# The ramp of a fused attention kernel: small copies ahead of GpSimd's products, TensorE run on empty margins, image 0's projection ahead of image 1's queries

### Which function is being tuned?

```python
x_ln = layernorm(x, ln_g, ln_b)                 # per token
q = x_ln @ wq + bq                              # also read as an image
o = gelu(depthwise_conv7x7_stride2(q_image) + dw_b)
offsets = conv1x1(o)                            # 256 positions with 2 coordinates
interp = bilinear_sample(x, refs + tanh(offsets))
k = v = interp @ wv + bv
attn = softmax((q @ mq_w + mq_b) @ (k @ mk_w + mk_b).T)   # 8 heads, 1024 x 256
z = attn @ (v @ mv_w + mv_b) @ mo_w + mo_b + x
out = gelu(layernorm(z) @ mlp_w + mlp_b) + z
# second layer: attention over a 2x2-pooled map of out, added to out with weight sigma
```

### Which lines change?

- On VectorE, `setup_orders` (two copies of 21 partitions) runs ahead of the first drains of the query image, and GpSimd's two products that make `conv_w` wait for those copies. The shift of the first half of image 0's norm comes behind the statistics of the second half.
- TensorE starts with 16 matmuls on the zeroed margins tile `qpad`, written to `ps_t` and read by nobody, in place of 8 transposes of `wq` behind the first weights. `turn_weights(wq)` comes behind the first half of the query image.
- `sampled(0, 0)` and `sampled(0, 1)` stand together on VectorE; one part of image 1's query image moves ahead of them, and the second group of image 0's later queries moves behind the keys, on TensorE, ScalarE and VectorE.
- In slot 7 of image 0, the projection `z` of its first half and the residual on VectorE run ahead of image 1's second queries.

```diff
--- before.py
+++ after.py
@@ -129,8 +129,8 @@
 
     order = [("qimg", 0, cb, jp) for jp in range(2) for cb in range(CB)]
     order += [("qh", 0, 0, 0)] + [("conv", 0, cb) for cb in range(CB)] + [("off", 0), ("qh", 0, 0, 1)]
-    order += [("qimg", 1, 1, jp) for jp in range(2)] + [("qh", 0, 1, hg) for hg in range(NHG)]
-    order += [("qimg", 1, 0, 0), ("kh", 0), ("qimg", 1, 0, 1), ("conv", 1, conv_halves(1)[0])]
+    order += [("qimg", 1, 1, jp) for jp in range(2)] + [("qimg", 1, 0, 0), ("qh", 0, 1, 0), ("kh", 0)]
+    order += [("qh", 0, 1, 1), ("qimg", 1, 0, 1), ("conv", 1, conv_halves(1)[0])]
     for b, s in slots():
         n, m, mm = b + 1, b - 1, b - 2
         cur, post, fin = b < B, 0 <= m < B, 0 <= mm < B
@@ -161,6 +161,8 @@
             order += [("conv", n, conv_halves(n)[1])]
         if s == 6:
             order += [("tp", m, 1), ("g", m, 1)] * post
+        if s == 7 and b == 0:
+            order += [("z", b, 0, jp) for jp in range(2)]
         if in_front(b, s, "qh1"):
             order += [("qh", n, 1, hg) for hg in range(NHG)]
         if s == 7:
@@ -181,7 +183,7 @@
             order += [("yt", m, 1, kt) for kt in range(CB)] * post
         if in_front(b, s, "kh"):
             order += [("kh", n)]
-        if s == 7:
+        if s == 7 and b:
             order += [("z", b, 0, jp) for jp in range(2)]
     m, mm = B - 1, B - 2
     order += [("mxt", m, UNITS - 1)] + [("znt", m, 0, kt) for kt in range(CB)]
@@ -669,10 +671,10 @@
 
             def keep_clock():
 
-                for _ in range(2):
-                    for nt in range(2):
-                        for kt in range(2):
-                            pe.transpose(ps_t[:, nt, kt * P:(kt + 1) * P], wq[:, kt, nt * P:(nt + 1) * P], ident)
+                pe.wait_ge(setup_pool, P_QPAD)
+                empty = qpad[:].rearrange("p q r x -> p (q r x)")
+                for n in range(16):
+                    pe.matmul(ps_t[:, 2 * (n % 2), :], empty[:, 0:P], empty[:, P:P + S_], start=True, stop=True)
 
             def multiply_weights(wt, m, ps):
                 for kt in range(2):
@@ -1013,8 +1015,13 @@
                 if s == 7 and post:
                     max_rows1(m)
                     project_g(m)
+                if s == 7 and b == 0:
+                    for_rest.wait(pe)
+                    project(b, 0, 0)
                 if cur:
                     scores(b, s, 1)
+                if s == 7 and b == 0:
+                    project(b, 0, 1)
                 if s == 0 and b == 0:
                     conv(n, conv_halves(n)[0], STEPS_OF_1[1])
                 if unit_of(b, s, 2):
@@ -1045,20 +1052,19 @@
                     keys(n)
                 if s == 6 and post:
                     scores1(m, 1)
-                if s == 7:
-                    if b == 0:
-                        for_rest.wait(pe)
+                if s == 7 and b:
                     for lh in range(2):
                         project(b, 0, lh)
                         if post:
                             shifted1(m, lh)
 
+            keep_clock()
             for_q.wait(pe)
+            q_image(0, 0, [0])
+            q_image(0, 1, [0])
             turn_weights(wq, ps_s[:, 0:2, :])
-            keep_clock()
-            for jp in range(2):
-                q_image(0, 0, [jp])
-                q_image(0, 1, [jp])
+            q_image(0, 0, [1])
+            q_image(0, 1, [1])
             setup_queries()
             setup_vectors()
             setup_query_bias()
@@ -1072,11 +1078,12 @@
             offsets(0)
             queries(0, 0, [1])
             q_image(1, 1)
+            q_image(1, 0, [0])
             setup_values()
-            queries(0, 1)
-            q_image(1, 0, [0])
+            queries(0, 1, [0])
             pe.wait_ge(setup_act, A_ALL)
             keys(0)
+            queries(0, 1, [1])
             q_image(1, 0, [1])
             conv(1, conv_halves(1)[0], STEPS_OF_1[0])
 
@@ -1406,13 +1413,14 @@
             offset_tanh(0)
             query_hi(0, 0, [1])
             setup_values()
-            query_hi(0, 1)
+            query_hi(0, 1, [0])
             act.wait_ge(setup_dve, D_BIAS)
             key_hi(0)
             for hg in range(NHG):
                 act.wait_ge(k_hi_done.sem, k_hi_done.at(0, hg + 1))
                 act.dma_start(k_st[32:64, 0, :, hg, :].bitcast(F32), k_parts[:, 0, hg, :].bitcast(F32)
                               ).then_inc(k_in[hg].sem, 16)
+            query_hi(0, 1, [1])
             for b, s in slots():
                 slot(b, s)
             tail(B - 1)
@@ -1773,6 +1781,8 @@
                     maxima(b, s, 1)
                 if unit_of(b, s, 3):
                     normalise(*unit_of(b, s, 3))
+                if s == 7 and b == 0:
+                    residual(b, 0)
                 if in_front(b, s, "qh1") and b == 0:
                     query_lo(n, 1)
                 if in_front(b, s, "conv0") and b == 0:
@@ -1807,7 +1817,7 @@
                     bias_rows(b, 0)
                 if s == 2 and post:
                     bias_rows(m, 1)
-                if s == 7 and cur:
+                if s == 7 and 0 < b < B:
                     residual(b, 0)
                 if s == 7 and b and n + 1 < B:
                     row_shift(n + 1, range(NJ))
@@ -1843,16 +1853,17 @@
             first, second = range(NJ), range(NJ, NT)
             half_stats(0, first)
             row_moments(0, first)
+            for_norm.wait(dve)
+            row_scale(0, first)
             half_stats(0, second)
-            for_norm.wait(dve)
-            row_norm(0, first)
+            row_shift(0, first)
             row_moments(0, second)
             row_norm(0, second)
+            setup_orders()
             for_image.wait(dve)
             dve.wait_ge(setup_pool, P_QPAD1)
             q_image(0, 0, [0])
             q_image(0, 1, [0])
-            setup_orders()
             q_image(0, 0, [1])
             q_image(0, 1, [1])
             setup_columns()
@@ -1870,14 +1881,14 @@
             query_lo(0, 0, [1])
             corner_weights(0)
             q_image(1, 1)
+            q_image(1, 0, [0])
             sampled(0, 0)
+            sampled(0, 1)
             query_lo(0, 1, [0])
-            sampled(0, 1)
-            query_lo(0, 1, [1])
-            q_image(1, 0, [0])
             dve.wait_ge(setup_dve, D_BIAS)
             key_lo(0)
             setup_values()
+            query_lo(0, 1, [1])
             q_image(1, 0, [1])
             for b, s in slots():
                 slot(b, s)
@@ -1985,6 +1996,8 @@
                     rows = slice(32 * (2 * px + py), 32 * (2 * px + py) + 32)
                     pool.tensor_copy(taps_by_plane[rows, :, 1 - py:, 1 - px:],
                                      taps[rows, :, 1 - py::2, 1 - px::2]).then_inc(setup_pool, 1)
+
+            pool.wait_ge(setup_dve, D_ORDERS)
             pool.wait_ge(xln_ready.sem, xln_ready.at(0, NT))
             pool.wait_ge(setup_pool, P_ONES + 4)
             for cb in range(CB):
```

### What did one profiled run look like?

How to read it: one execution, slowest core, us unless ns; L and a number is a source line. 1 busy time by engine, 2 the same in 40 slices (tenths; PEclk the granted TensorE clock), 3 DMA queues, 4 the chain that set the end, 5 groups by cost and what they waited for, 6 DMA issues and landing times.

```text
span 516.5 us, 9270 instructions
## 1 busy us (share of the span) xinstructions
PE 454.1 (88%) x3719; PEld 314.8 (61%) x3719; DVE 290.2 (56%) x609; ACT 212.1 (41%) x338; POOL 121.0 (23%) x163
## 2 busy tenths in 40 slices
PE   0979979988779999989899999989899897988966
PEld 0836746645467676656677666756677574665735
DVE  3827546846564366768863264468537737527243
ACT  1122112545326135774335245745263574562340
POOL 5700301176002000593002002771021030100000
PEclk9979899989889999999999999999999898999989
DMA  7199776571935970275047900483127200000112
GB/s 211 56 124 223 146 119 119 87 166 74 133 41 78 153 173 3 82 107 81 2 119 99 185 4 14 102 104 51 52 61 98 82 2 1 2 3 1 42 41 83
DMA packets 30489, 42.90 MB, mean 83 GB/s; under 512 B 6075, under 2 KB 21230, under 8 KB 30446
## 3 DMA queue, kind: packets, MB, share of 16 engines
q1 hardware_dynamic: 23598, 34.82, 36.6%
q0 software_dynamic: 3584, 4.50, 3.7%
q10 hardware_dynamic: 3264, 2.99, 2.9%
HBM read 16.16 MB, written 4.19 MB: 39 GB/s over the span
## 4 chain that ended last, share of the span: by engine, by line
PE 57%; DVE 13%; DMA 10%; ACT 6%; POOL 6%; issue 5%; SPq 1%; another core or an unknown queue 1%; ACTq 0%; DVEq 0%; POOLq 0%
PE ps_d L757 8%; PE ps_d L882 5%; PE ps_d L859 5%; PE ps_d L959 5%; PE ps_v L848 4%; PE ps_s L806 4%; PE ps_d L777 4%; PE ps_t L825 4%; PE ps_d L745 3%; PE ps_v L842 3%; DMA xa<-in_x_dram 3%; PE ps_d L901 2%; DVE mx L1605 2%; POOL samp L1926 2%; DMA q_st<-q_parts 2%
## 5 line engine op out<-in xcount | busy, mean ns | idle before, releaser
L1219 ACT ACTIVATE prob<-ps_t 128x1024 f32<-128x1024 f32 x64 | 65.4, 1022 | 95.9 <-PE ps_t L825 91.9
L1605 DVE TENSOR_REDUCE mx<-ps_s 128x4 f32<-128x1024 f32 x64 | 78.2, 1222 | 27.8 <-PE ps_s L806 26.2
L1898 POOL DMA_DIRECT2D q_st<-mx_t x64 | 34.1, 534 | 250.0 <-ACT mx_t L1211 233.6
L806 PE MATMUL ps_s<-k_st,q_st 96*128 96x256 f32 x256 | 50.7, 321 | 12.6 <-DVE mx L1605 8.5
L757 PE MATMUL ps_d<-cstack,conv_w 128*32 128x256 f32 x1024 | 58.9, 382 | 0.4 <-DMA cstack<-qpad 0.3
L806 PEld LDWEIGHTS ps_s<-k_st,q_st 96*128 96x128 f32 x256 | 36.6, 194 | 25.2 <-DVE mx L1605 13.6
L757 PEld LDWEIGHTS ps_d<-cstack,conv_w 128*32 128x32 f32 x1024 | 33.5, 109 | 24.2 <-issue 3.8
L825 PE MATMUL ps_t<-q_st,k_st 98*128 98x256 f32 x256 | 43.1, 292 | 4.8 <-ACT zt L1278 3.0
L825 PEld LDWEIGHTS ps_t<-q_st,k_st 98*128 98x128 f32 x256 | 36.0, 195 | 7.1 <-issue 5.1
L1619 DVE TENSOR_TENSOR att<-ps_v,rden 128x256 f32<-128x256 f32 x32 | 13.6, 424 | 42.8 <-ACT rden L1230 42.8
L842 PE MATMUL ps_v<-prob,vh 128*32 128x256 f32 x512 | 35.1, 392 | 1.4 <-DVE att L1619 1.0
(11 more groups left out here) (178 smaller groups left out, 738.5 us busy)
## 6 DMA issues: line engine op xcount, KB each, us to landing
q_st<-q_parts SPq DMA_DIRECT2D x42, 256.0 KB, 6.8
xa<-in_x_dram SPq DMA_DIRECT2D x8, 512.0 KB, 10.1
z_all<-in_x_dram SPq DMA_DIRECT2D x8, 512.0 KB, 8.8
out_dram<-z_all SPq DMA_DIRECT2D x8, 512.0 KB, 2.6
cstack<-qpad SPq DMA_DIRECT2D x22, 180.5 KB, 5.7
k_st<-cstack SPq DMA_DIRECT2D x22, 128.0 KB, 4.0
q_st<-z_all SPq DMA_DIRECT2D x6, 256.0 KB, 5.6
cstack<-att SPq DMA_DIRECT2D x6, 180.5 KB, 8.1
```

Source lines behind the costliest of these rows:

```text
L806: ins = pe.matmul(ps_s[:, h, :], q_st[0:96, hg * HQ + h, c0 + half * P:c0 + (half + 1) * P], k_st[0:96, b % 2, h, hg, :], start=True, stop ...
L1219: drain(act.activation(prob[:, u % 2, 2 * pr:2 * pr + 2].rearrange("p h m s -> p (h m) s"), ps_t[:], ACT.Exp), t_ring, "t", b, u, pr)
L1605: drain(dve.tensor_reduce(mx[:, u % 2, half, :], ps_s[:], AX.X, ALU.max), s_ring, "s", b, u, half)
```

### How long did it take before?

| | |
|---|---|
| median of 3 runs | 520.94 us (520.87 to 521.98) |
| the profiled execution's own time | 518.39 us |
| its span | 516.5 us |
| TensorE matmul busy | 454.1 us, 88% of the span |
| VectorE, ScalarE, GpSimd busy | 56%, 41%, 23% |
| chain that ended last | TensorE 57%, VectorE 13%, DMA 10%, ScalarE 6%, GpSimd 6%, issue 5% |
| TensorE busy from 0 to 12.4 us, 12.4 to 15, 26 to 34 | 0, 2.58 and 4.84 us |
| TensorE busy from 66 to 78 us, 135 to 160 | 8.82 and 21.89 us |
| granted clock from 26 to 34 us, 34 to 50, 135 to 160 | 0.64, 0.97 and 0.88 |

### What was expected?

The ramp was taken as bound by a chain of VectorE and DMA, the slots behind by TensorE. 520.9 - 4.5 (ramp) - 2.7 (slot 7) = 513.7 us, set to 514.0 for a lower clock; range 510.8 to 517.8.

### Did it help?

Faster: a run takes 1.1% less time than it did.

| | before | changed |
|---|---|---|
| median of 21 runs | 521.99 us | 514.92 us |
| the profiled execution's own time | 518.39 us | 512.36 us |
| its span | 516.5 us | 510.6 us |
| TensorE, VectorE busy | 454.1, 290.2 us | 454.9, 286.2 us |
| mean granted clock in the profiled execution | 0.967 | 0.980 |

The ratio of changed to before is 0.9885, with a 95% interval of 0.9861 to 0.9910: about 6.0 us less of 522 (4.7 to 7.3). A profile is one execution, and single executions differ by some microseconds; the profiled one of before was 3.6 us under the median. Ratios are of the executions in the faster of the chip's two states alone, while medians are of all executions, so the two need not agree exactly.

The account below looks back on a forecast made before the run.

Parts of the forecast that it names:

- the ramp: Start of the kernel: VectorE's two copies, freed from GpSimd contention, let the query image's last drain end 4.5 us earlier.
- image 0's projection: Slot 7: projection and residual moved ahead ready the normalised rows some 4 us earlier, closing TensorE's 2.93 us hole; 2.7 us.
- The run on empty margins: First matmuls: with the reordered norm worth about 1 us there, mainly keeping TensorE ahead of VectorE.
- The keys: TensorE's reordering around the keys fills a wait for stacked keys and gives no more than a few tenths.
- a serial chain: Behind the last drain: stacking, image 1's load, norm, positions, corners and last samples at 67.09 us all move along.
- Slower through a lower clock: Slots behind the ramp: denser TensorE work lowers the clock; two per cent costs 9 us, about 523; slower's chance 0.03.

### Why was the prediction right in its sum, and wrong in its split?

**The sum.** Forecast were 514.0 us, 4.5 us from the ramp and 2.7 from image 0's projection; measured 514.92, a ratio of 0.9885, about 6.0 us less. The total came out by luck: two terms missed in opposite directions. The ramp as made brought nothing that can be measured, and slot 7 brought about twice what it was given.

**The main cause is slot 7, not the ramp.** With the projection and the residual of image 0 moved ahead of image 1's second queries, and nothing else changed, the kernel took 0.9891 of the time before, 5.7 us less. With all of the change but this it took 1.0007. The forecast counted only the closing of a 2.93 us hole of TensorE ahead of image 0's normalised rows. The move also put a part of the projection into an idle 2.67 us that TensorE spent on the score maxima, and without the two holes the granted clock no longer fell: from 131 to 140 us and 148 to 156.5 us it was 0.81 and 0.80 before, and 1.00 in the changed kernel. The stretch from the values ahead of the projection to the first `mlp` matmuls shrank from 30.47 to 25.39 us, 2.7 us by less idle time and 2.4 by less busy time for the same matmuls. That term was mis-sized: 2.7 forecast, 5.1 in the trace, 5.7 (2.2 to 9.1) in the time. Its size is not firm in single executions: over the traces of all kernels the stretch took 29.7, 30.5, 31.3 and 32.8 us with slot 7 as before, and 25.4 us in two and 29.8 us in two with slot 7 changed. In the latter two a hole of 3.8 or 3.9 us stood ahead of the normalised rows, with the granted clock at 0.50 behind it.

**The step that failed: the ramp.** "They then fall at about 17.5 ... and the last drain ends near 22.2 ... it rests on the copies' time alone." The copies did fall from 4.56 to 0.43 us once GpSimd's products waited for them; made alone, this change took 0.9893 of the time before (0.9854 to 0.9933). But the last drain did not rest on their time alone. With the copies alone moved it ended at 24.78 us, waiting for TensorE's matmuls, so 2.0 of the 4.5 us came from the copies; the rest needed the earlier matmuls as well. That contention made the copies slow is seen one by one: in the kernel before they took 0.93 and 3.71 us and ended at 21.78 and 25.42 us, each 0.13 us behind one of GpSimd's two products (21.65 and 25.29). The Trainium skill, SBUF — State Buffer, section on the two separate sides, tells of a pair of ports that VectorE and GpSimd lock against each other for a whole instruction, when a VectorE operation runs in its two-port mode or reads two SBUF inputs. The trace agrees as far as it goes: copies from SBUF to SBUF waited out a product each and ran ten times longer in sum, while drains that read PSUM took 0.76 us for two beside the products. In which mode the copies ran, no trace shows.

But the same change moved the turning of `wq` on TensorE behind the first half of the query image. ScalarE's copy of the turned weights then ended at 18.3 us, and the second half of the norm's `rs`, which does not need it, stands behind it in ScalarE's program. VectorE idled 3.28 us for `rs`, TensorE 2.82 for VectorE, and the last drain ended at 25.0 us. GpSimd's products, which wait for the copies, ended at 28.1 us and not at about 26, still ahead of the convolution's first matmul (31.5). This is the step that failed: the forecast gave the turning's new place no term and did not follow who waits for its result. With that one line put back ahead, the last drain ended at 22.2 us, where the forecast had it; this ramp alone, without slot 7, took 0.9835, 8.6 us less, and the whole change 0.9792, 10.8 us less. So the late turning cost about 9 us without slot 7 (1.0007 against 0.9835) and 4.8 us with it (0.9885 against 0.9792), roughly what the copies alone had won (5.6 us) or more.

**The run on empty margins** was, with the reordered norm, put at about 1 us at the first matmuls. The first 16 matmuls of the query image took 3.69 us from 13.54 us on, as long as the next 16 (3.72), and started 1.5 us earlier than before (15.04). In the kernel before, TensorE's first four transposes took 1.12 us, where the same four took 0.60 in the changed kernel. But TensorE was not kept ahead of VectorE, as it was to be: it waited 2.82 us for it. The Trainium skill, TensorE: Matmul & The Clock Gate, section "What's actually happening", says that the throttled state is the default and activity releases it. The durations agree, while the granted clock printed for the slow transposes (12.4 to 15 us) is 1.00, so the trace does not show the lower level there. What the run is worth in the total was not measured alone.

**The keys.** Everything behind the last drain was to move along as a serial chain. The last samples came 2.5 us earlier (64.60 against 67.09), but the first scores 1.1: the keys took 3.10 us and the queries behind them 2.48, where the keys had taken 1.97, with a mean granted clock of 0.84 from 66 to 76.45 us, where it had been 1.00. A few tenths were forecast for the new order. Put back, the kernel took 0.9892 (0.9808 to 0.9976), no difference from 0.9885 that can be measured. The thought that the new order lost time, because the keys ran at the lower clock behind a 3.96 us hole, fell: with the old order the hole was 2.63 us and the keys as slow, 3.40 us.

**Slower through a lower clock** did not happen: the mean granted clock was 0.967 before and 0.980 after in the profiled executions.

**Whether the gains add up** is open. The mended ramp (8.6 us) and slot 7 (5.7) would give 14.3, and together gave 10.8; the difference of 3.5 us lies within the intervals. The one trace of the two together has a hole of 3.89 us ahead of the normalised rows: their making stands on VectorE behind the second queries' drain, which waits for a DMA of 10.70 us that stacks the first. Slow matmuls follow. But the trace of the changed kernel with the keys' old order has nearly the same hole (3.81 us) without the mended ramp, so the hole is not shown to be its price. Open is also the full size of the ramp's effects: the last drain moves by 2.0 us with the copies alone and by 4.6 with the mended ramp, while the times fall by 5.6 (3.5 to 7.6) and 8.6 us (6.4 to 10.9). With the copies alone moved, TensorE no longer idled 2.29 us ahead of the first queries and the granted clock from 28 to 34 us was 1.00 in place of 0.52, yet in that trace the first scores started 1.4 us later than before, behind gathered corners that took 11.51 us, and the span was the same 516.5 us. So where these 5.6 us are won is not shown.

### What carries over to other kernels?

When a change moves an instruction, look up who reads its result, and what else stands behind that reader in the reader's own program: a small wait can hold up work that has nothing to do with it. Count a hole on TensorE at its length, and allow for slow matmuls behind it, which come behind some holes and not behind others. Where a change has several parts, a right total says little: test each part alone, since one of them may be giving back what another wins. And look at more than one trace before a wait is called closed.

### What did the runs show of the hardware?

- A hole is not always paid alike: 2.82 us of idle time at 20.4 us was followed by 16 matmuls in 3.72 us in one execution and in 5.17 us (granted clock 0.76) in another, with the same code up to there. A hole of 2.67 us in slot 7 stood in all four traces of kernels with slot 7 as before: the four score matmuls behind it took 0.91, 1.17 and 1.22 us in three and 0.74 in the fourth.
- Two copies of 21x128 elements, from SBUF to SBUF, took 4.56 us beside GpSimd's two products and 0.43 without them; each ended 0.13 us behind a product.
- The last gathered corners took 8.98 us in one trace and 11.24 us in another with the same ramp. Together with slower keys (3.75 us against 1.97) behind the longer wait, this moved the first scores from 77.51 to 80.98 us.
